# A conditioned transformer block with two attentions: gate products and modulation columns placed elsewhere at the start, casts and splits handed to GpSimd in the last head pairs, waits and stores of the end moved

### What is the reference?

```python
def _L0_cond_ref(x, c, W_mod, b_mod, W_qkv, W_out, b_out, W1, b1, W2, b2):
    mod = silu(c) @ W_mod + b_mod
    sh_msa, sc_msa, g_msa, sh_mlp, sc_mlp, g_mlp = jnp.split(mod, 6, axis=-1)
    x = x + g_msa * _attention(_modulate(_layernorm(x), sh_msa, sc_msa), W_qkv, W_out, b_out)
    x = x + g_mlp * _ff(_modulate(_layernorm(x), sh_mlp, sc_mlp), W1, b1, W2, b2)
    return x

def _L1_cond_ref(x, emb, gate_msa, norm_g, norm_b, Wq, bq, Wk, bk, Wv, bv, emb_W, emb_b, sn_g, sn_b, out_W, out_b):
    xn = layer_norm(x, norm_g, norm_b)
    q = softmax((xn @ Wq + bq).reshape(B, T, H, dh), axis=-1)
    k = softmax((xn @ Wk + bk).reshape(B, T, H, dh), axis=1)
    v = (xn @ Wv + bv).reshape(B, T, H, dh)
    ctx = jnp.einsum('bnhd,bnhl->bhdl', k, v)
    y = jnp.einsum('bnhd,bhdl->bnhl', q, ctx).reshape(B, T, D)
    scale, shift = jnp.split(silu(emb) @ emb_W + emb_b, 2, axis=-1)
    h = layer_norm(y, sn_g, sn_b) * (1.0 + scale) + shift
    return x + gate_msa * (silu(h) @ out_W + out_b)
```

### Which lines change?

At the start: the first columns of W_mod are loaded on the queue of SP ahead of the second half of x; the columns of the two gates are loaded earlier. Six of the eight gate products stand between the first half of the first norm and the first projection, the other two behind the second projection; the second half of the norm comes after the first projection. The eight columns for the MLP's and the last norm's modulation, before in two blocks of four, stand one by one behind eight items. VectorE does the first modulation and the broadcast of Silu(cond) earlier, and GpSimd splits the first weights between the two halves of the norm. In the last pair of each batch the cast of attention outputs to float32r goes from ScalarE to GpSimd; GpSimd's splits come later. In pair 0 a projection's cast comes before a fill. At the end the transposes of the last norm no longer stand behind two waits, a one-column Silu after the second query exponential has the function's table loaded there, and the last store is in four parts (4, 2, 1 and 1 tiles of 128 rows) for two of 4.

```diff
             ("max", 1, 0), ("max", 1, 1), ("max", 1, 2)]
-GATES_AFTER = [("max", 0, 3), ("max", 0, 4), ("max", 0, 5), ("max", 0, 6), ("max", 0, 7), ("max", 1, 0), ("max", 1, 1),
-               ("max", 1, 2)]
-EMBEDDING_BEFORE = ("v", 1)
+EARLY_GATES = 6
+COLUMNS_AFTER = [("v", 0), ("max", 0, 3), ("max", 0, 4), ("v", 1), ("max", 0, 5), ("v", 2), ("max", 0, 6), ("max", 0, 7)]
+COLUMNS = (6, 7, 8, 9, 12, 13, 14, 15)
 BESIDE_W1 = {2 * n + 1: ("proj", k) for n, k in enumerate((0, 1, 3, 2))}
...
     return False, b * POOL_ADDS + p * POOL_PAIR + s - s // TT
-RING_FIRST, RING_NEXT, RING_MAIN = (4, 0, 1, 3), (0, 1), (0, 1, 2)
+RING_FIRST, RING_NEXT, RING_MAIN = (4, 3, 0, 1), (0, 1), (0, 1, 2)
 def ring_uses():
...
         def lnT_ps(b, k, h, j):
-            return ps[:, (2 if (b, k, h) == (0, 0, 1) else 4) + j, :]
+            return ps[:, (6 if (b, k, h) == (0, 0, 1) else 4) + j, :]
         qv_ps = [ps[:, t if t < 4 else 4 + t % 2, :] for t in range(TT)]
-        early_ld, cols_ld, emb_ld, const_ld = sem("early_ld"), sem("cols_ld"), sem("emb_ld"), sem("const_ld")
+        early_ld, gates_ld, cols_ld, emb_ld, const_ld = (
+            sem("early_ld"), sem("gates_ld"), sem("cols_ld"), sem("emb_ld"), sem("const_ld"))
         vec_ld, vecT_full, vec_done = (
...
             for h in range(2):
+                if h == 1:
+                    sp.dma_start(Wm[:, :, 0:2 * D], W_mod.rearrange(rows, p=P)[:, :, 0:2 * D]).then_inc(early_ld, 16)
                 sp.dma_start(xs[:, h * 4:h * 4 + 2, :], x_v[0, :, h * 4:h * 4 + 2, :]).then_inc(xq_ld[h], 16)
...
             load_w(0, 0)
+            for gate in (2, 5):
+                gs = slice(gate * D, (gate + 1) * D)
+                sp.dma_start(Wm[:, :, gs], W_mod.rearrange(rows, p=P)[:, :, gs]).then_inc(gates_ld, 16)
+            load_wv(0, 0)
             sp.dma_start(Wm[:, :, 3 * D:5 * D], W_mod.rearrange(rows, p=P)[:, :, 3 * D:5 * D]).then_inc(cols_ld, 16)
-            load_wv(0, 0)
             sp.dma_start(We[:, :, :], emb_W.rearrange(rows, p=P)).then_inc(emb_ld, 16)
...
             n = 0
-            for dst, src in [(Wm[:, :, 2 * D:3 * D], W_mod.rearrange(rows, p=P)[:, :, 2 * D:3 * D]),
-                             (Wm[:, :, 5 * D:6 * D], W_mod.rearrange(rows, p=P)[:, :, 5 * D:6 * D]),
-                             (gb[:, 0, :], b_mod[2 * D:3 * D].partition_broadcast(P)),
+            for dst, src in [(gb[:, 0, :], b_mod[2 * D:3 * D].partition_broadcast(P)),
                              (gb[:, 1, :], b_mod[5 * D:6 * D].partition_broadcast(P))] \
...
                     load_w(b + 1, 1)
-                for h in range(2):
-                    sp.wait_ge(resid_done, b * 24 + 16 + 4 * (h + 1) + Y_CREDIT)
-                    sp.dma_start(out_v[b, :, h * 4:h * 4 + 4, :], xs[:, h * 4:h * 4 + 4, :]).then_inc(x_st, 16)
-                sp.wait_ge(x_st, (b + 1) * 32)
+                for ts in (slice(0, 4), slice(4, 6), slice(6, 7), slice(7, 8)):
+                    sp.wait_ge(resid_done, b * 24 + 16 + ts.stop + Y_CREDIT)
+                    sp.dma_start(out_v[b, :, ts, :], xs[:, ts, :]).then_inc(x_st, 16)
+                sp.wait_ge(x_st, (b + 1) * 64)
                 if b < B - 1:
...
                 g_.tensor_tensor(OT[:, p, c * CH:(c + 1) * CH], o_raw[:, :], rec[:, :], ALU.mult).then_inc(norm_done, 1)
+            def attention_lead(b, p, cs):
+
+                pool.wait_ge(norm_done, (b * PAIRS + p) * 2 + (1 if cs.stop == CH else 2) + 1)
+                g_.tensor_copy(OTh[:, p, cs], OT[:, p, cs]).then_inc(oh_done, 1)
+
             def attention_rest(b, p):
...
             pool.wait_ge(consts, 1)
-            layer_norm(0, 0)
-
+            layer_norm(0, 0, [0])
             split_w(0, 0)
+            layer_norm(0, 0, [1])
             pool.wait_ge(xnl_done, 2)
...
                             attention_rest(b, p - 2)
-                        if last and s in (6, 10):
-                            attention_rest(b, PAIRS - 3 if s == 6 else PAIRS - 2)
+                        if last and s == 9:
+                            attention_rest(b, PAIRS - 3)
+                        if last and s == 10:
+
+                            pool.wait_ge(neg_full, 2 * g + 2)
+                            attention_lead(b, PAIRS - 2, slice(0, T))
+                            attention_rest(b, PAIRS - 2)
+                        if last and s == 12 and b < B - 1:
+                            split_w(b + 1, 0)
+                        if last and s == 13:
+
+                            pool.wait_ge(fill_done, (b + 1) * PAIRS * STEPS)
+                            attention_lead(b, PAIRS - 1, slice(0, CH))
                         if s == TT and 0 < p < PAIRS - 1:
...
                                 split_w(b, p + 2)
-                            elif p == PAIRS - 2 and b < B - 1:
-                                split_w(b + 1, 0)
                         if last and s in VECTOR_ADDS:
...
                     v.tensor_copy(affs[:, b, 1, 0, :], mc[:, 0:2, b]).then_inc(msa_done, 1)
-            def shift_scale_columns():
-                dve.wait_ge(modps, 1)
-                for b in range(B):
-                    v.tensor_tensor(mc[:, 6:10, b], ps[:, 0, 8:16].rearrange("p (j b) -> p j b", b=B)[:, :, b],
-                                    cols[:, 6:10], ALU.add).then_inc(mod_step, 1)
-
-            def embedding_columns():
+            def modulation():
                 dve.wait_ge(vecT_full[1], 1)
-                dve.wait_ge(modps, 2)
+                dve.wait_ge(modps, 3)
                 v.tensor_copy(cols2[:, :], ps[:, 4, 16:38]).then_inc(vec_done[1], 1)
...
                 for b in range(B):
+                    v.tensor_tensor(mc[:, 6:10, b], ps[:, 4, 0:8].rearrange("p (j b) -> p j b", b=B)[:, :, b],
+                                    cols[:, 6:10], ALU.add).then_inc(mod_step, 1)
                     v.tensor_tensor(mc[:, 12:16, b], ps[:, 4, 8:16].rearrange("p (j b) -> p j b", b=B)[:, :, b],
...
             def gate_rows(b):
-                dve.wait_ge(modps, 3 + b)
+                dve.wait_ge(modps, 1 + b)
+                dve.wait_ge(const_ld, 16 * N_CONST_DMAS)
                 v.tensor_tensor(gates[:, b, 0:2, :], ps[:, 2 + b, :].rearrange("p (g d) -> p g d", g=2),
...
                     tile_statistics(xs, t)
+                    if t == 5:
+                        dve.wait_ge(vec_done[0], 1)
+                        first_modulation()
                 statistics(0, 0, h)
-                scale_rows(0, 0, h, xs)
-            dve.wait_ge(vec_done[0], 1)
-            first_modulation()
-            for h in range(2):
-                norm_rest(0, h)
-            shift_scale_columns()
-            for item in PROLOGUE:
-                beside_item(0, item)
-                if item == ("proj", 2):
+                if h == 0:
                     dve.wait_ge(silu_done, 1)
...
                             v.tensor_copy(scb[:, b, k, :], sc[:, b, k:k + 1].to_broadcast([P, P])).then_inc(scb_done, 1)
+                scale_rows(0, 0, h, xs)
+            for h in range(2):
+                norm_rest(0, h)
+            for item in PROLOGUE:
+                beside_item(0, item)
+                if item == ("max", 0, 5):
+                    gate_rows(0)
                 if item == ("max", 0, 6):
-                    embedding_columns()
+                    gate_rows(1)
                 if item == ("max", 1, 0):
-                    gate_rows(0)
-            gate_rows(1)
+                    modulation()
             for b in range(B):
...
             act.dma_start(vecs1[4:16, :], b_mod.rearrange("(j p) -> j p", p=P)).then_inc(vec_ld[0], 16)
-            act.dma_start(Wm[:, :, 0:2 * D], W_mod.rearrange(rows, p=P)[:, :, 0:2 * D]).then_inc(early_ld, 16)
             act.wait_ge(vec_done[0], 1)
...
             def attention_lead(b, p, cs):
-                last_half = p == PAIRS - 1 and cs.stop == CH
-                act.wait_ge(norm_done, (b * PAIRS + p) * 2 + (1 if last_half else 2) + 1)
+                act.wait_ge(norm_done, (b * PAIRS + p) * 2 + 2 + 1)
                 one = bass.ds(p, 1)
...
                             take_negative_maxima(b, p + 1, 0)
+                        wanted = product_beside(p, d)
+                        if wanted and p == 0 and d == 0:
+                            projection(b, wanted[0], 1 - par, wanted[1], RING[b, p, wanted[1]][0])
                         if d < 7 or not last:
                             fill(S + 1)
-                        wanted = product_beside(p, d)
-                        if wanted:
+                        if wanted and not (p == 0 and d == 0):
                             projection(b, wanted[0], 1 - par, wanted[1], RING[b, p, wanted[1]][0])
-                        if p > 0 and d == (4 if last else LEAD_STEP):
+                        if 0 < p < PAIRS - 1 and d == LEAD_STEP:
                             attention_lead(b, p - 1, slice(0, T))
-                        if last and d == 6:
-
```

(50 more changed lines are left out.)

### Where does the old version spend its time?

One profiled execution on the slowest core, in us unless ns is written; L12 is line 12 of the kernel. 1 busy time (PEld: TensorE's weight loads), 2 busy tenths in 40 slices (PEclk: granted clock), 3 DMA queues, 4 the chain that ended last, 5 costly groups with the idle time before them and its releaser, 6 DMA issues. The chain is left out here.

```text
span 1114.1 us, 17757 instructions
## 1 busy us (share of the span) xinstructions
PE 1085.5 (97%) x6844; PEld 713.9 (64%) x6844; DVE 731.5 (66%) x1130; ACT 732.1 (66%) x864; POOL 671.4 (60%) x363
## 2 busy tenths in 40 slices
PE   7999999999999999999999999999999999999997
PEld 6656555656556654788786566565556565558986
DVE  4646656566656668876885557565666566777676
ACT  3167777777777778484255777777777777865443
POOL 2069697979787978000003977977979797900000
PEclk7999999999999999999999999999999999999999
DMA  5000100000000010201002010000000000020100
GB/s 165 20 1 12 37 21 10 1 11 11 11 1 10 11 48 1 86 1 48 1 1 85 11 39 10 11 10 2 20 4 7 11 1 1 2 80 6 39 1 39
DMA packets 22720, 24.63 MB, mean 22 GB/s; under 512 B 1478, under 2 KB 19820, under 8 KB 22636
## 3 DMA queue, kind: packets, MB, share of 16 engines
q1 hardware_dynamic: 22332, 22.95, 6.5%
q10 hardware_dynamic: 304, 0.53, 0.1%
HBM read 21.38 MB, written 2.10 MB: 21 GB/s over the span
## 5 line engine op out<-in xcount | busy, mean ns | idle before, releaser
L786 DVE TENSOR_REDUCE mpart<-ps 128x1 f32<-128x512 f32 x512 | 328.9, 684 | 207.4 <-PE ps L1385 206.8
L639 POOL TENSOR_TENSOR acc<-acc,pb 128x1024 f32<-128x1024 f32 x176 | 431.3, 2451 | 42.2 <-ACT pb L1205 22.8
L1205 ACT ACTIVATE pb<-ps 128x1024 f32<-128x1024 f32 x256 | 258.4, 1022 | 143.5 <-PE ps L1415 142.7
L1436 PE MATMUL ps<-pb,vn 128*64 128x512 f32 x1024 | 247.5, 605 | 0.9 <-ACT o_raw L1179 0.9
L1165 ACT COPY ps<-mb 128x1024 f32<-128x1024 f32 x222 | 225.8, 1017 | 18.2 <-ACT pb L1205 0.7
L1385 PE MATMUL ps<-pt 64*128 64x512 f32 x1536 | 233.6, 409 | 4.2 <-DVE mpart L786 3.7
L1385 PEld LDWEIGHTS ps<-pt 64*128 64x128 f32 x1536 | 134.1, 185 | 123.8 <-issue 86.8
L1415 PE MATMUL ps<-pt 64*128 64x512 f32 x1536 | 200.4, 391 | 3.4 <-ACT ps L1165 2.9
L1415 PEld LDWEIGHTS ps<-pt 64*128 64x128 f32 x1536 | 143.2, 184 | 46.0 <-ACT ps L1165 11.1
L508 POOL TENSOR_TENSOR rstd<-veps,nhalf 128x4 f32<-128x4 f32 x16 | 18.1, 1130 | 220.1 <-DVE veps L717 220.1
L1436 PEld LDWEIGHTS ps<-pb,vn 128*64 128x64 f32 x1024 | 62.3, 136 | 114.1 <-issue 82.2
(11 more groups left out here) (171 smaller groups left out, 1634.9 us busy)
## 6 DMA issues: line engine op xcount, KB each, us to landing
wraw<-in_L_cond_W_qkv_dram SPq DMA_DIRECT2D x32, 128.0 KB, 2.3
wvraw<-in_L_cond_W_qkv_dram SPq DMA_DIRECT2D x16, 128.0 KB, 2.2
Wof<-in_L_cond_W_out_dram SPq DMA_DIRECT2D x2, 1024.0 KB, 5.4
W1s<-in_L_cond_W_dram SPq DMA_DIRECT2D x2, 1024.0 KB, 5.0
W2s<-in_L_cond_W_dram SPq DMA_DIRECT2D x2, 1024.0 KB, 7.6
out_dram<-xs SPq DMA_DIRECT2D x4, 512.0 KB, 2.7
xs<-in_x_dram SPq DMA_DIRECT2D x4, 256.0 KB, 5.3
x_next<-in_x_dram SPq DMA_DIRECT2D x2, 512.0 KB, 5.1
```

The costliest lines, as they stand in the source:

```text
L639: g_.tensor_tensor(acc[:, c, :, :], other, pb[:, s % 4, :, :], ALU.add).then_inc(presum_done, 1)
L786: v.tensor_reduce(mpart[:, h * TPC + t, kc:kc + 1], ring[bank], AX.X, ALU.max).then_inc(ring_free[bank], 1)
L1205: a.activation(pb[:, s % 4, :, :], st[s % 2], ACT.Exp, scale=DH ** -0.5).then_inc(exp_done, 1)
L1436: i = mm(o_ps[h * DH:(h + 1) * DH, :], vn[p // 2 % 2][:, t, p % 2 * P + h * DH:p % 2 * P + (h + 1) * DH], pb[:, s % 4, h, :], start=(t == ...
```

### How fast was the old version?

| | |
|---|---|
| time, median of 3 (lowest to highest) | 1114.65 us (1111.98 to 1115.82) |
| the profiled execution: time, span | 1115.85 us, 1114.1 us |
| busy: TensorE, VectorE, ScalarE, GpSimd | 97%, 66%, 66%, 60% |
| mean granted clock of TensorE | 0.991 |
| TensorE busy in 0 to 20 us, granted clock | 14.15 us, 0.80 |
| TensorE busy in 1080 to 1100 us, granted clock | 16.37 us, 1.00 |

### Faster or slower?

The edit saved 1.0% of the run time.

The kernel after takes 1102.26 us (median; 1101.6 to 1103.25) where the one before takes 1113.38 us beside it: a ratio of 0.9899, 95% interval 0.9876 to 0.9921, so about 11 us less.

A forecast was written before the change was run, and what follows sets the result against it. It took three places, each with its own limit, TensorE setting the pace at the start. Start 2.5, last pairs 1.2, batch ends 1.0 and some tenths for the smaller last store made about 4.8 us: 1109.8 us, range 1105 to 1114.

The forecast's parts named there:

- the limit at the start: At the kernel's start TensorE sets the pace, with hardly a gap once the first W_mod columns have landed at 10.7 us.
- The start: Start of the kernel: cheaper columns and gates, a steadier clock and an earlier W_mod load together gain 2.5 us.
- the price of the gates: First pair's list: eight gates 2.8 us and a four-column block 1.84 us leave, eight columns 3.7 us enter; 0.9 us gained.
- The clock in the list: Behind the tiny products at 37.3 us the clock falls, losing 1.3 us; spread columns should spare most of it.
- The early load and the gap: At the start: earlier W_mod load may give 0.5 us; six gates replacing the block at 17.6 us win little alone.
- The last pairs: Last pair of each batch: ScalarE loses two casts, 1.04 and 0.62 us, the first largely hidden; 0.6 us each, 1.2 in all.
- The fear, named in the forecast: GpSimd's added casts slow VectorE's additions; part of the slower case at 1118 us, chance of slower 0.08.
- The ends: End of each batch: table load leaves the path but delays query copies 0.75 us; with earlier transposes 0.5 us each, 1.0 in all.
- The way to the other side: Gates wait for weights, clock stays low, VectorE's additions slow: some 4 us more than is won, 1118 us; slower 0.08.

### Why was the prediction wrong?

The change made the kernel 11 us faster, 1102.26 us, where 1109.8 us with a range of 1105 to 1114 had been forecast. The direction and the limit at the start were right; the sum was less than half of what came, because the start was under-sized and one reordering had no term at all.

**The main cause.** With the start of the change alone the kernel took 1108.68 us beside 1114.48: about half of the gain. Most of that is work that left the list of the first pair's items, which keeps TensorE busy but for 1.3 to 1.5 us of waits: eight gate products (4.43 us) and a block of four columns (1.78 us) went out of it, and eight single columns (3.84 us) came in. The rest is an earlier start of the list and a clock that no longer falls in it. With the eight gate products put back into that list, the time rose from 1102.26 to 1106.02 us; with the single columns gathered in two blocks, to 1103.49 us. The other half are small waits later: in pair 0 (1104.06 us with the old order put back), in the last pair of the first batch, and at the ends.

**The start, forecast at 2.5 us.** It measured 4.6 us by the ratio of runs, and 6.36 us to the first exponential in the two traces. This is the term that failed, and the step in it is the price of the gates. I had charged 3.7 us for eight single columns against 2.8 us for the eight gates and 1.84 us for the block of four, so 0.9 us of gain. The 2.8 us came from reading a row of 0.70 us with x2 as two gate products. The program has eight gate products in the list, and the trace has eight such rows: x2 are TensorE's two records of one product. One gate with the next item in the timeline of the kernel before:

```profile
46.20 0.70 PE L1322 MATMUL ps<-Wm,scb 128*128 128x256 f32 x2
...
46.83 0.96 PE L1385 MATMUL ps<-pt 64*128 64x512 f32 x6
```

One single column with the next item in that of the kernel after:

```profile
40.73 0.61 PE L1328 MATMUL ps<-sc,We 128*128 128x2 f32 x4
...
41.26 0.96 PE L1398 MATMUL ps<-pt 64*128 64x512 f32 x6
```

From start to next start, and at full clock (the kernel before with 28 dummy transposes for 20, whose list of 27.04 us had no fall), the eight gates took 4.43 us and not 2.8, and the block 1.78 us; in the kernel after, the eight columns took 3.84 us, near the 3.7 forecast. That is 2.4 us of gain. The other 0.5 us between this list of 27.04 us and the one of 24.14 us after lie in the starts of the items between and in waits of 1.31 us for 1.52. So the list lost 2.9 us by its work, and not 0.9. The gates put back into the list of after made it longer by only 2.8 us, although they took 4.70 us there: 1.31 us of waits for VectorE's maxima were gone, and the columns took 3.33 us. That this equals the 2.8 us forecast is chance.

**The clock in the list, forecast at 1.3 us.** The size was right for the profiled execution. There it fell behind the block of four tiny products; the same list without the fall was 1.47 us shorter, and two blocks put into the kernel after brought one fall and 1.6 us back. But it does not fall in every execution. Of 25 executions of the kernel before whose clock is listed, the six with a mean granted clock of 1.00 took 1109.47 to 1112.6 us, and the fifteen with 0.991 to 0.993 took 1114.3 to 1116.45 us. The kernel after took 1101.6 to 1103.25 us at 1.00, so about 10 us of the gain stand without the clock.

**The early load and the gap.** These I gave 0.5 us and almost nothing. The first maxima came 1.98 us earlier in the two traces; this part differs by execution, and in four other traces with the start of the change they came at 24.09 to 25.72 us, where after has 25.59. The early part is limited by the chain through ScalarE and VectorE's norm, since the first projection waited 2.06 us for it, and with a shorter warm-up TensorE ran the columns and gates at half pace and the kernel took 1101.56 us. What the gates in the gap give beside a shorter list is that the clock is high when the projections come: without them TensorE was idle for 5.26 us, and the first projection took 0.76 us for 0.47. The Trainium skill, page "TensorE: Matmul & The Clock Gate", section "What's actually happening", says that the array's clock is let through at half or full rate by how busy the engine has lately been. The traces agree in that the clock fell within the 5.26 us; idle for 2.06 us, it did not fall. The length of the idle time alone does not settle it: in the kernel before the clock fell at 11.9 us, when TensorE was at work again after 1.52 us of idle time.

**Pair 0, not priced.** The change puts a projection's cast on ScalarE ahead of a fill, and I gave it no time. With the old order put back the kernel took 1104.06 us, 1.8 us more, and pair 0 of the two batches 2.75 us longer in the trace; against the kernel before, pair 0 gained 1.54 and 0.4 us. The wait could be read before any run, in the waits of the kernel before from 57 to 76 us:

```profile
PE ps L1385 <- DVE mpart L786: 1.2, 1, 1.2
```

TensorE waits there once, for 1.2 us, for a maximum on VectorE. VectorE is late because its subtraction waits for ScalarE's cast, and the cast stands behind a fill of 1.02 us that nobody needs yet. In the kernel after, cast and maxima follow without this wait (timeline):

```profile
55.91 0.58 ACT L1146 CAST pt<-ps 128x512 fp32r<-128x512 f32 x1
...
58.27 0.89 PE L1398 MATMUL ps<-pt 64*128 64x512 f32 x6
```

**The last pairs, forecast at 1.2 us.** The sum was near (1.46 us gained to the first output product in the first batch, 0.38 lost in the second), but the reason was wrong. Moving ScalarE's two casts gave nothing in the second batch, where the last pair took 35.51 us for 35.53 to its last exponential. In the first batch it took 33.96 us for 36.97. Two differences stand in its traces. ScalarE's wait for GpSimd fell from 2.11 to 0.37 us, as the split of the next batch's weights, which only the first batch has, moved out of the pair before. And the two additions on VectorE ahead of the row sums fell from 4.74 to 2.54 us, as GpSimd's subtraction no longer stood beside them. How much each gave is not shown: that rests on the two traces, not on a run with this part alone. The Trainium skill, page "SBUF — State Buffer", section "SBUF: two separate sides", says that VectorE and GpSimd share one port pair, which one instruction holds for itself until it ends. The trace agrees as far as it goes: the 4.74 us began 0.5 us behind the start of a subtraction of 2.84 us on GpSimd and ended 2.41 us behind its end, and the 2.54 us had only a small power operation beside them. The fear, named in the forecast, that GpSimd's casts would slow VectorE's additions came true. In the first batch later pairs of additions took 5.11 us beside a cast and a subtraction and 3.85 us beside a split and a cast, for 2.55, and the output product waited 1.07 us for VectorE. In the second batch two additions took 5.39 us for 4.74, beside a subtraction and the cast, and a single one, beside the next subtraction, 3.39 us for 1.22.

**The ends, forecast at 1.0 us.** The first batch gave 1.07 us from the query products to the last product, the second 0.03. The forecast had the table load delay the query copies by about 0.75 us at its new place, and that held: from the second query exponential's start to these copies it took 2.48 us for 1.81, so 0.67 more in both batches. In the second batch nothing hides it, and it uses up what the earlier transposes and the missing load give back: the transposes wait 0.17 us for VectorE where they waited 0.54 us for a copy, and their own copy begins 0.70 us behind them, for 1.18. In the first batch the value products of the next batch run meanwhile. The stores in parts gave 0.8 us from the last residual to the end (3.10 to 2.30 us). A further 1.6 us in the profile are a low clock at the very end of that execution of the kernel before; two other traces with the same old end have no such fall, so no run shows that the change removed it.

**The way to the other side.** TensorE was to wait for the gates' weights, which would have cost 4 us. It did not wait for them; the gates began at 13.2 us, straight behind the transposes.

### What carries over to other kernels?

Before you multiply a row of the trace by a count, check against the program how many products the row holds: x2 was one product here, not two. Price an item of a full list from its start to the next start, and look at the waits too, as they can take up what is added. Go through every moved line, also the one-line swap on an engine that is not the bottleneck: ask which wait of the bottleneck ends behind it, as with the cast ahead of a fill. Put products that have to be made anyway, not dummy ones, into a gap ahead of dense work. Tiny products that stand together can bring the clock down; they did so in two of four blocks in this list.

### What did the runs show of the hardware?

A block of four columns (16 records of products with two moving elements, 1.95 us) dropped the granted clock to 0.5 for 3.4 us in one place, and the same block 8 us later did not; in the kernel before it dropped the clock in one execution and not in another with a longer warm-up. TensorE's first microseconds can run at half pace while the windows show a granted clock of 1.00: six gate products took 4.17 us in the kernel with the start alone and 2.75 us in the kernel after, both at 1.00, so the durations decide there. And the time of the kernel before ranged from 1109.47 to 1116.45 us with a mean granted clock of 1.00 to 0.991; its profiled execution shows the clock at 0.5 for 17.1 us at the start, and one of the kernel with the longer warm-up for 6.8 us. The kernel after stayed within 1101.6 to 1103.25 us.
